# Grouped convolution and projection: GpSimd sums most parts of W, evictions and first operands in another order, raw convolutions one part sooner

## What was changed

GpSimd takes `sum_w` of quads 4 to 15 and two sums of y of pair 1. The first load of x comes in four pieces, each awaited by its own group. Samples 3, 4 and 5 are convolved after quads 8, 10 and 12 in place of 9, 11 and 13, and the loads of samples 4, 5 and 6 are issued earlier, sample 6 ahead of block 1. Block 2 is loaded in two halves. `x_max` of sample 6 and the first operand of pair 1 stand ahead of the evictions, further operands and the first scales and combine stand before group 0's slots, `sum_w(15)` of ScalarE stands behind the copies of `tt`, and the units of group 1's convolution come one slot sooner. The new semaphores are `s_xfirst` (one per group) and `pool_sums`.

```diff
@@ -55,6 +55,8 @@
+POOL_SUMS = 4
+
 LORA_ROWS = [(0, 1), (16, 2), (32, 3), (48, 1), (64, 2), (80, 1)]
@@ -115,7 +117,7 @@
-    return 2 if G == 0 else 0
+    return 1 if G == 0 else 0
@@ -368,8 +372,11 @@
         def x_arrived(eng, n):
-            if n < RAW and n % 2 == 0:
-                eng.wait_ge(s_xeven, 16 * (n // 2 + 1))
+            if n == 0:
+                for g in range(GROUPS):
+                    eng.wait_ge(s_xfirst[g], 16)
+            elif n < RAW and n % 2 == 0:
+                eng.wait_ge(s_xeven, 16 * (n // 2))
             else:
@@ -414,7 +421,10 @@
             sp.dma_start(g_raw, g_d.rearrange("p (s m) -> p s m", s=SHIFTS)).then_inc(s_graw, 16)
-            load_x(0)
+            for g in range(GROUPS):
+                at = g * XGROUP + (g > 0)
+                sp.dma_start(x_buf(0)[:, at:(g + 1) * XGROUP + 1],
+                             xq_d[0, :, at:(g + 1) * XGROUP + 1]).then_inc(s_xfirst[g], 16)
             load_x(1)
@@ -436,33 +446,35 @@
                         sp.dma_start(first_out[:, q], xr_d[n, :, cols]).then_inc(s_fin, 16)
-                if j == 9:
                     sp.wait_ge(conv_done, 12)
                     load_x(4)
+                if j == 9:
                     for q in range(4):
...
                         load_tile(0, 0, 0, q)
-                if j == 11:
                     sp.wait_ge(conv_done, 16)
...
                     load_block(0)
+                if j == 13:
+                    sp.wait_ge(conv_done, 24)
+                    load_x(6)
                 if j == 14:
                     load_block(1)
-                    sp.wait_ge(conv_done, 24)
-                    load_x(6)
-            for q in range(4):
-                load_tile(0, 0, 1, q)
-            store_wo_b(15)
-            load_block(2)
+                if j == 15:
+                    sp.dma_start(ring[:, 16384:20480], wsc_d[W_AT[2], :, 0:4096]).then_inc(s_ring[2], 16)
+                    for q in range(4):
+                        load_tile(0, 0, 1, q)
             for q in range(4):
...
                 sp.dma_start(out_d[n, :, cols], first_out[:, q]).then_inc(s_fout, 16)
+            store_wo_b(15)
+            sp.dma_start(ring[:, 20480:24576], wsc_d[W_AT[2], :, 4096:8192]).then_inc(s_ring[2], 16)
@@ -603,6 +615,20 @@
             pool.wait_ge(bst_zero, 1)
+            def sum_w(j):
+                b12, b11, b22, b21 = (quad(j)[:, i * CHUNK:(i + 1) * CHUNK] for i in range(4))
+                pool.wait_ge(w_used, j + 1)
+                pool.wait_ge(wl1_ready, j + 1)
+                pool.wait_ge(wt_ready, j)
+                if j >= 8:
+                    pool.wait_ge(wsum_ready, 2 * (j - 8) + 2)
+                nc.gpsimd.tensor_tensor(b11, b12, b11, ALU.subtract).then_inc(pool_sums, 1)
+                nc.gpsimd.tensor_tensor(b12, b22, b12, ALU.subtract).then_inc(pool_sums, 1)
+                pool.wait_ge(pool_sums, 3 * (j - POOL_SUMS) + 2)
+                nc.gpsimd.tensor_tensor(b22, b22, b11, ALU.subtract).then_inc(pool_sums, 1)
+                pool.wait_ge(pool_sums, 3 * (j - POOL_SUMS) + 3)
+                nc.gpsimd.tensor_tensor(b21, b21, b22, ALU.subtract).then_inc(wt_ready, 1)
+
             for row, part in LORA_ROWS:
@@ -619,17 +645,29 @@
                                        :, :, c, p]).then_inc(s_table, 16)
+            sum_w(POOL_SUMS)
             pool.wait_ge(row_ready, 1)
...
                 gather_b(s, 0, s)
+            for j in range(POOL_SUMS + 1, 8):
+                sum_w(j)
             col(WX + 1, PM_W1)
...
                 gather_b(s, 1, s)
-            for pr in range(2):
-                col(ycol(pair_no(0, pr)), PM_Y0 + pr)
-            col(X0 + RAW, pm_x(RAW))
+            for j in range(8, QUADS):
+                sum_w(j)
+                if j == 10:
+                    col(ycol(pair_no(0, 0)), PM_Y0)
+                if j == 13:
+                    col(ycol(pair_no(0, 1)), PM_Y1)
+                if j == 14:
+                    col(X0 + RAW, pm_x(RAW))
+            pool.wait_ge(op_low[1], op_no(0, 1, 0) + 1)
+            pool.wait_ge(yt_ready, conv_no(sample(0, 3), GROUPS - 1) + 1)
+            nc.gpsimd.tensor_tensor(y_half(2, 0), y_half(2, 0), y_half(3, 0), ALU.subtract).then_inc(op_sum[1], 1)
+            nc.gpsimd.tensor_tensor(y_half(3, 0), y_half(3, 0), y_half(3, 1), ALU.add).then_inc(op_sum[1], 1)
             pool.wait_ge(tt_ready, 2)
@@ -787,11 +825,11 @@
                 copy_raw(0, g)
+            copy_raw(1, 0)
+            copy_raw(1, 1)
             act.wait_ge(as_ready, 1)
...
                                  scale=scl[:, AX_:AX_ + 1]).then_inc(ah_ready, 1)
-            copy_raw(1, 0)
-            copy_raw(1, 1)
             bound_w(5)
@@ -800,15 +838,15 @@
                     high_w2(j - 1)
-                if j == 3:
+                if j == 5:
                     act.wait_ge(trows_done, 1)
...
                     sum_w(7 + j)
-            sum_w(15)
             for s in range(2):
...
                 nc.scalar.activation(tt[:, s, 0], tt_ps(s, 0), ACT.Identity).then_inc(tt_ready, 1)
+            sum_w(15)
             for g in range(2):
@@ -820,23 +858,21 @@
                     high_w2(j - 1)
-                if j == 9:
+                if j in (8, 10, 12):
                     for g in range(GROUPS):
-                        copy_raw(3, g)
-                        sum_raw(3, g)
+                        copy_raw(j // 2 - 1, g)
+                        sum_raw(j // 2 - 1, g)
                 if j == 11:
-                    for g in range(GROUPS):
-                        copy_raw(4, g)
-                        sum_raw(4, g)
                     high_op(0, 0, 0)
...
                     high_op(0, 0, 3)
-                    for g in range(GROUPS):
-                        copy_raw(5, g)
-                        sum_raw(5, g)
             high_op(0, 1, 0)
+            high_op(0, 0, 4)
+            high_op(0, 0, 6)
             high_w2(15)
+            high_op(0, 1, 1)
+            high_op(0, 0, 2)
@@ -852,16 +888,11 @@
                 if G == 0:
-                    if t == 0:
-                        high_op(0, 1, 1)
-                        high_op(0, 0, 4)
-                        high_op(0, 0, 6)
-                        high_op(0, 0, 2)
                     if t == 1:
                         high_op(0, 1, 3)
-                        high_op(0, 1, 6)
                         high_op(0, 0, 5)
                     if t == 2:
+                        high_op(0, 1, 6)
                         high_op(0, 1, 4)
@@ -1229,8 +1260,8 @@
             transpose_raw(1, 2)
+            transpose_raw(1, 3)
             w_max(7)
-            transpose_raw(1, 3)
             dve.wait_ge(wbound_ready, 2)
@@ -1243,7 +1274,8 @@
                         stack_first(s)
-                sum_w(j)
+                if j < POOL_SUMS:
+                    sum_w(j)
             dve.wait_ge(wsum_ready, 16)
@@ -1259,36 +1291,37 @@
                 low_w2(j - 1)
+                if j in (8, 10, 12):
+                    for g in range(GROUPS):
+                        transpose_raw(j // 2 - 1, g)
+                if j == 8:
+                    y_bound(0)
                 if j == 11:
                     y_scale(0)
-                if j == 15:
-                    y_scale(1)
-                    x_max(RAW)
-                    break
-                sum_w(j)
-                if j == 9:
-                    for g in range(GROUPS):
-                        transpose_raw(3, g)
-                    y_bound(0)
-                if j == 11:
-                    for g in range(GROUPS):
-                        transpose_raw(4, g)
                     low_op(0, 0, 0)
...
                 if j == 12:
+                    y_bound(1)
                     y_sum(0, 0, 3)
...
                     low_op(0, 0, 3)
-                    for g in range(GROUPS):
-                        transpose_raw(5, g)
-                    y_bound(1)
+                if j == 14:
+                    y_scale(1)
+            x_max(RAW)
+            low_op(0, 1, 0)
             for s in range(2):
...
                     evict_first(1, s, c)
-            low_op(0, 1, 0)
-            sum_w(15)
+            low_op(0, 0, 4)
+            low_op(0, 0, 6)
+            x_scales(RAW)
+            combine(1, 0)
+            y_sum(0, 0, 2)
+            y_sum(0, 0, 4)
             low_w2(15)
+            low_op(0, 1, 1)
+            low_op(0, 0, 2)
@@ -1309,8 +1342,9 @@
                 if m is not None and m % 2 == 0:
-                    x_scales(sample(G + 1, m // 2))
-                    combine(G + 1, m)
+                    if (G, m) != (0, 0):
+                        x_scales(sample(G + 1, m // 2))
+                        combine(G + 1, m)
                     y_scales(sample(G + 1, m // 2))
@@ -1321,20 +1355,11 @@
                 if G == 0:
-                    if t == 0:
-                        low_op(0, 1, 1)
-                        low_op(0, 0, 4)
```

(27 more changed lines are left out.)

## What the kernel has to compute

```python
def _L0_cond_ref(x, c, weight, c_weight, bias):       # x (32, 128, 2048), weight (128, 32, 9)
    out = lax.conv_general_dilated(x, weight, window_strides=(1,), padding=[(4, 4)],
                                   dimension_numbers=('NCH', 'OIH', 'NCH'), feature_group_count=4)
    ctx = jnp.einsum('nd,od->no', c, c_weight)
    return out + ctx[:, :, None] + bias[None, :, None]

def _L0_ffn_ref(x, weight, bias, lora_A, lora_B, lora_start_indices):   # weight (2048, 2048)
    y = jnp.einsum('bsd,od->bso', x, weight) + bias
    seg = jnp.searchsorted(lora_start_indices, jnp.arange(x.shape[0]), side='right') - 1
    adapter_idx = jnp.clip(seg - 1, 0, lora_A.shape[0] - 1)
    lo = jnp.einsum('bsr,bor->bso', jnp.einsum('bsd,brd->bsr', x, lora_A[adapter_idx]), lora_B[adapter_idx])
    return y + jnp.where((seg > 0)[:, None, None], lo, 0)

x = x + _L0_ffn_ref(_L0_cond_ref(x, cond_128, weight, c_weight, fside_S_0), ffn_weight, ffn_bias, ...)
```

## Where the time went without the edit

| what | before |
|---|---|
| median of 3 runs | 1541.14 us (1538.35 to 1543.58) |
| profiled execution, time / span | 1538.11 us / 1536.3 us |
| TensorE, VectorE, ScalarE, GpSimd busy | 1482.8, 1129.4, 498.3, 113.4 us |
| TensorE busy in 0-20, 20-40, 40-60, 60-80 us | 12.94, 13.54, 19.73, 20.00 us |
| TensorE busy in 180-200, 200-220, 220-240, 240-260, 260-280 us | 20.00, 8.87, 20.00, 6.05, 19.88 us |
| granted TensorE clock in the same five stretches | 1.00, 0.76, 0.98, 0.62, 0.96 |
| last product of quad 15 ends | 205.8 us |
| first float16 product / first convolution of group 1 | 217.8 us / 256.2 us |
| VectorE, the four operations of one quad's sum (128x512) | 0.68, 0.68, 0.69, 0.69 us |
| ScalarE, high half of four blocks (128x2048) | 1.99 us |
| issue / landing of sample 6 of x | 200.37 us / 214.86 us |

### Its profile

One profiled execution on the slowest core, in us unless ns is written; L12 is line 12 of the kernel. 1 busy time (PEld: TensorE's weight loads), 2 busy tenths in 40 slices (PEclk: granted clock), 3 DMA queues, 4 the chain that ended last, 5 costly groups with the idle time before them and its releaser, 6 DMA issues.

```text
span 1536.3 us, 20391 instructions
## 1 busy us (share of the span) xinstructions
PE 1482.8 (97%) x8011; PEld 774.9 (50%) x8011; DVE 1129.4 (74%) x1746; ACT 498.3 (32%) x627; POOL 113.4 (7%) x138
## 2 busy tenths in 40 slices
PE   6999976999999999999999999999999999999997
PEld 5446633555455555555455555555455555544443
DVE  7777868887987887778877887778877887752221
ACT  3475533233433333233322333233232333220000
POOL 1520010000100000010100000010100001010000
PEclk9999987999999999999999999999999999999999
DMA  9996765586866867577766867577766867677796
GB/s 391 320 372 228 265 250 206 216 298 229 287 221 243 282 236 277 212 264 278 267 236 230 298 224 273 212 271 265 260 242 227 304 234 265 220 247 259 272 389 283
DMA packets 82142, 405.21 MB, mean 264 GB/s; under 512 B 9056, under 2 KB 9056, under 8 KB 61568
## 3 DMA queue, kind: packets, MB, share of 16 engines
q1 hardware_dynamic: 75040, 383.18, 68.4%
q0 software_dynamic: 6432, 19.57, 4.1%
q10 hardware_dynamic: 576, 1.16, 0.2%
HBM read 338.79 MB, written 65.09 MB: 263 GB/s over the span
## 4 chain that ended last, share of the span: by engine, by line
PE 80%; DVE 4%; DMA 3%; ACT 1%; issue 1%; SPq 0%; DVEq 0%; ACTq 0%
PE out_ps L1515 22%; PE out_ps L1506 22%; PE out_ps L1508 22%; PE conv_ps L1431 9%; PE out_ps L1448 2%; DMA ring<-w_blocks_scratch 2%; PE mix_ps L1504 1%; DMA xq<-in_xq 1%; DVE ops L1006 1%; PE mix_ps L1511 1%; DVE ops L978 0%; DVE tiles L1083 0%; ACT ops L720 0%; DVE front L1147 0%; ACT ops L751 0%
## 5 line engine op out<-in xcount | busy, mean ns | idle before, releaser
L1506 PE MATMUL out_ps<-ring,ops 128*128 128x512 f16 x1680 | 637.1, 379 | 6.0 <-DMA ring<-w_blocks_scratch 6.0
L1508 PE MATMUL out_ps<-ring,ops 128*128 128x512 f16 x1680 | 637.3, 379 | 0.0
L1515 PE MATMUL out_ps<-ring,ops 128*128 128x512 f16 x1680 | 636.2, 379 | 0.0
L1083 DVE SCALAR_TENSOR_TENSOR tiles<-out_ps,oinv,tiles 128x512 f32<-128x512 f32 x210 | 157.0, 748 | 225.5 <-PE out_ps L1448 114.2
L1515 PEld LDWEIGHTS out_ps<-ring,ops 128*128 128x128 f16 x1680 | 164.6, 98 | 198.9 <-issue 1.1
L1506 PEld LDWEIGHTS out_ps<-ring,ops 128*128 128x128 f16 x1680 | 163.6, 97 | 193.4 <-DVE tiles L1083 5.1
L1508 PEld LDWEIGHTS out_ps<-ring,ops 128*128 128x128 f16 x1680 | 163.8, 98 | 131.6
L768 ACT ACTIVATE cv<-conv_ps,es 128x512 f32<-128x512 f32 x104 | 71.5, 687 | 481.1 <-PE conv_ps L1431 475.5
L1431 PE MATMUL conv_ps<-front,g_sp 128*128 128x256 f16 x1248 | 154.5, 274 | 14.3 <-DVE front L1147 14.2
L779 ACT ACTIVATE front<-front,scl 128x1024 f16<-128x1024 f32 x104 | 113.8, 1141 | 166.2 <-DVE front L1139 166.2
L751 ACT ACTIVATE ops<-y,scl 128x1024 f16<-128x1024 f32 x105 | 116.3, 1139 | 110.7 <-PE out_ps L1448 51.3
(11 more groups left out here) (147 smaller groups left out, 1212.4 us busy)
## 6 DMA issues: line engine op xcount, KB each, us to landing
ring<-w_blocks_scratch SPq DMA_DIRECT2D x112, 2048.0 KB, 8.8
tiles<-in_xr SPq DMA_DIRECT2D x124, 256.0 KB, 6.6
out<-tiles SPq DMA_DIRECT2D x124, 256.0 KB, 6.9
xq<-in_xq SPq DMA_DIRECT2D x29, 1026.5 KB, 5.2
w_blocks_scratch<-ops SPq DMA_DIRECT2D x16, 1024.0 KB, 6.6
ring<-in_wq SPq DMA_DIRECT2D x12, 1024.0 KB, 13.7
w_blocks_scratch<-ops SPq DMA_DIRECT2D x16, 768.0 KB, 6.2
y<-in_xq SPq DMA_DIRECT2D x3, 1026.5 KB, 8.2
```

The costliest lines, as they stand in the source:

```text
L1083: nc.vector.scalar_tensor_tensor(tile, out_ps[:, bank(G, p, i, pr), :], oinv[:, pair_no(G, pr), p:p + 1], tile, ALU.mult, ALU.add).then_in ...
L1506: nc.tensor.matmul(out_ps[:, bk, :], yh, w_ring[:, b % RING, k, 0], start=(fresh and k == 0), stop=False, skip_group_check=True)
L1508: nc.tensor.matmul(out_ps[:, bk, :], yh, w_ring[:, b % RING, k, 1], start=False, stop=False, skip_group_check=True)
L1515: ins = nc.tensor.matmul(out_ps[:, bk, :], yl, w_ring[:, b % RING, k, 0], start=False, stop=(k == KH - 1), skip_group_check=True)
```

## Forecast, written ahead of the run

TensorE was taken to set the pace from 60 to 206 us, VectorE after that. Gains of 17 us in two gaps and 5 us in front, less 3 us of backlog, made 19 us: 1522 us, range 1512 to 1531.

## Timing with the edit

Change in run time: +2.2%.

The kernel became slower. The changed kernel takes 1571.01 us (median of 4, 1570.61 to 1575.27) against 1539.94 us before (median of 4), a ratio of 1.0218 with a 95% interval of 1.0195 to 1.0241, or 31 us more. The range that was predicted, 1512 to 1531 us, does not hold it. The profiled spans are 1569.4 and 1536.3 us.

A forecast was written before the change was run, and what follows sets the result against it.

The forecast's parts named there:

- the two gaps at the end of the float32 part: TensorE's idle 11.1 us after the last quad and 13.9 us before group 1's first convolution; together about 17 us less.
- reordered work in front: Before the quads, reordered copies, transposes and sum_w(15) act on waits of 3.4, 3.3 and 3.2 us; 5 us gained.
- 3 us of backlog: In the first slots of group 0, a backlog on VectorE was to take back 3 us of the gain.
- about 4.5 us: Time of one quad's sum on GpSimd, against 2.75 us on VectorE; quad 14's sum was to end at T-2.3.
- 1.1 us for 512: One GpSimd operation of a quad's sum on 512 columns, scaled from 1.67 us for 784 columns.
- The way to the other side: GpSimd and VectorE slow each other until sums outlast a quad's 6.9 us of products; about 1549 us, chance 0.03 slower.
- The gap before the first float16 product: TensorE's 11.1 us idle for the evictions after quad 15; not closed, but about 5 us shorter, first eviction at T+6.5.
- VectorE's wait of 7.6 us for sample 6 of x: Ahead of the evictions, VectorE awaits this sample until 214.9 us; loading it before block 1 should remove the wait.

## Review

### Why the prediction was wrong

The forecast was 1522 us, 19 us faster: 17 us from the two gaps at the end of the float32 part, 5 us from reordered work in front, less 3 us of backlog. The change made the kernel 31 us slower (1571.01 against 1539.94 us).

**Main cause.** The step that failed is the one that put a part's sum on GpSimd at "about 4.5 us" and let it begin as soon as the part's products end. It counted the instructions and left out what lies between them. GpSimd also takes the maxima across partitions, and going from one of those to a subtraction left it idle for 7 to 12 us, the way back for 6 to 9 us. The change puts four maxima among its sums, two of them in the tail: the sum of part 14 began at 228.9 us although its products had ended near 208 us, its low half on VectorE came at 236.1 us, and the evictions that TensorE awaits stand behind it. TensorE's gap before the first float16 product grew from 11.1 to 26.4 us. With the four maxima of this stretch replaced by one-column copies and all sums left on GpSimd, the ratio to the kernel before fell from 1.0218 to 1.0056, so about 25 of the 31 us hung on them, give or take 4. A one-column subtraction put behind a maximum in the kernel before began 7.1 us after it, a copy at once.

The row was there to be read. The one GpSimd subtraction that the price was taken from, 1.67 us for 784 columns, carried in the same line 10.5 us of idle time put down to "issue". It follows a maximum and a cast, and the cast had started at once. The way back stood there too: GpSimd's next maximum came after 6.9 us, also put down to "issue". The forecast read the duration and passed over the idle time.

The Trainium skill, in GPSIMD Engine Reference, section "Instruction dispatch", says that the first call to a freshly loaded kernel on GpSimd also pays some 6 us for loading it, "with no visible profile instruction". No run here shows whether the gaps are such a load. They too have no instruction in the profile, and those of 6.1 to 7.2 us are near that size; the 11.1 and 12.0 us in the tail are longer.

**The size of the sums.** The forecast scaled GpSimd's 1.67 us for 784 columns down to 1.1 us for 512. That was too low even without gaps: one operation on 512 columns took 1.25 us undisturbed, not 1.1, and 1.4 to 2.2 us on average, so the four operations of a sum took 6.4 us. With the sums (the two of y too) moved back to VectorE as well, the ratio fell further from 1.0056 to 0.9984. That is 11 us, give or take 4, for the slow sums, for the hindrance between the two engines, and for the gap of 7.6 us that the run with copies still had before its first sum: there ScalarE's copy of the raw rows of t and the stack behind it made TensorE wait 3.6 and 2.0 us, as in the changed kernel. How the 11 us divide among the three was not tried.

**The way to the other side.** It was named as GpSimd and VectorE slowing each other until a sum takes longer than a part's 6.9 us of products, at 1549 us, with a chance of 0.03. The direction came true; the mechanism was mostly another one and the price more. The hindrance is real, but smaller than the gaps.

**The gain of the new order.** The forecast gave 17 + 5 us to the order and the moved sums together, and did not part them. With no arithmetic on GpSimd, the kernel of the new order took 1533.73 against 1535.98 us, a ratio of 0.9984 (0.9968 to 1.0000): about 2 us. Nor did the relief of VectorE add anything: with the four maxima out of the way, the sums on GpSimd still cost 11 us against sums on VectorE. Part by part, with all sums on VectorE:
- In front: of 10 us of waits, 5 were to go. The float32 part ended 1.6 us sooner (204.1 against 205.7 us). TensorE's wait for ScalarE's copy `tt`, 3.2 us, went; the wait for the last transpose before the quads grew from 3.4 to 5.6 us, and those for ScalarE's copies of the raw convolutions from 3.3 to 3.6.
- The gap before the first float16 product: said to shrink by 5 us. It went from 11.1 to 5.9 us. The size came out, but not by the forecast's path, which had the sums on GpSimd: there it grew.
- The first convolution of the next group came 19.6 us sooner with one product fewer ahead of it, 14 us net, near the 17 of the forecast. But by the end of the kernel only 4 us were left in the spans (1532.5 against 1536.3 us). The forecast of "3 us of backlog" was too small, and the convolutions one slot sooner were counted as free. They put the low half of x behind the first operand of group 1 and an extra eviction on VectorE, and TensorE waited for it again by 3.0 and 2.6 us later in the group. With the units back at their old slots the ratio was 0.9936 (0.9916 to 0.9957), about 7 us better than with them one slot sooner, and these two waits were gone.

What held: VectorE's wait of 7.6 us for sample 6 of x went once its load was issued ahead of the block; with the sums back on VectorE its maximum ran at 206.9 us in place of 214.9 us.

### What to carry to other kernels

Before giving an engine a new kind of instruction, read how it starts after the kinds it already runs: the idle time in the row of the nearest case, above all where it is put down to "issue", is part of the price. On GpSimd keep maxima across partitions and arithmetic with two inputs in separate stretches, or leave one of them to another engine; a copy of one input went between two sums, and behind a maximum, without a gap, but a subtraction behind a maximum and a cast still came after 10.5 us of idle time. And work moved to an earlier slot is free only if that slot is not already full on the engine that bounds it; look at what else shares the slot in every later turn, not at the first one alone.

### What the runs showed of the hardware

The gap from a maximum across partitions to a subtraction with two inputs was 7.1 us in a stretch where the DMA engines moved 12 GB/s, 7.2 us at 172 GB/s, and 12.0 and 11.1 us at 284 and 296 GB/s in the tail of the changed kernel. Yet the first sum of the changed kernel, after a DMA issue at 412 GB/s, began after 7.8 us. Whether traffic stretches the gap stays open. The way back took 6.1 us at 3 GB/s, 6.3 us at 162 GB/s and 9.1 us at 298 GB/s.

GpSimd and VectorE stopped each other here for whole instructions. VectorE's low half and GpSimd's subtractions in the changed kernel, two timelines of 93 to 103 us:

```profile
93.64 5.22 DVE L1009 SCALAR_TENSOR_TENSOR ops<-ring,scl,ops 128x2048 f16<-128x2048 f32 x1 [12.03 <-ACT ops L758]
```

```profile
94.20 1.28 POOL L625 TENSOR_TENSOR ring<-ring 128x512 f32<-128x512 f32 x1
95.42 1.27 POOL L626 TENSOR_TENSOR ring<-ring 128x512 f32<-128x512 f32 x1
96.77 3.20 POOL L628 TENSOR_TENSOR ring<-ring 128x512 f32<-128x512 f32 x1
100.06 2.66 POOL L630 TENSOR_TENSOR ring<-ring 128x512 f32<-128x512 f32 x1
```

The low half, 2.35 us by itself, took 5.22 us. The first two subtractions ran at full speed in it, and the third took 3.20 instead of 1.26 us and ended 1.1 us after the low half did. Counted back from its end at 98.86 us, the low half's own 2.35 us begin at 96.5 us, where the second subtraction ends; counted back from its end at 99.97 us, the third's own 1.26 us begin at 98.7 us, where the low half ends. That is the pattern of a lock held for an instruction, not of a shared rate. Why the two subtractions went first, though the low half's row begins 0.56 us before theirs, stays open. The Trainium skill describes such a lock in SBUF — State Buffer, section "SBUF: two separate sides": the pair of ports that the two engines share is an exclusive lock, and a VectorE instruction with two inputs in SBUF takes part in it when GpSimd's instruction reads SBUF. The trace agrees, with the numbers above.
